# One kernel for masked graph attention and two mixing layers: the instruction lists of all five engines written anew

**Trace summary.** How to read it: one execution, slowest core, us unless ns; L and a number is a source line. 1 busy time by engine, 2 the same in 40 slices (tenths; PEclk the granted TensorE clock), 3 DMA queues, 4 the chain that set the end, 5 groups by cost and what they waited for, 6 DMA issues and landing times.

```text
span 283.6 us, 7390 instructions; the slowest of 8 cores (279.5 to 283.6 us)
## 1 busy us (share of the span) xinstructions
PE 265.4 (94%) x2611; PEld 169.4 (60%) x2611; DVE 243.7 (86%) x675; ACT 180.6 (64%) x432; POOL 175.6 (62%) x218
## 2 busy tenths in 40 slices
...
GB/s 154 320 295 48 2 6 165 2 15 191 41 284 185 186 2 74 39 127 62 146 7 37 113 59 161 84 39 124 139 1 2 48 101 3 0 0 60 77 125 111
DMA packets 51716, 25.77 MB, mean 91 GB/s; under 512 B 43104, under 2 KB 49504, under 8 KB 51552
## 3 DMA queue, kind: packets, MB, share of 16 engines
...
...
## 4 chain that ended last, share of the span: by engine, by line
PE 82%; DVE 6%; DMA 4%; POOL 3%; issue 2%; ACT 1%; SPq 0%; DVEq 0%; ACTq 0%
PE ps L558 35%; PE ps L564 15%; PE ps L659 11%; PE ps L632 7%; PE ps L674 6%; PE ps L619 5%; DMA wt<-nat 2%; DMA x_res<-in_x 2%; PE ps L607 1%; PE ps L683 1%; PE ps L625 1%; DVE xn L897 1%; DVE ln_st L872 1%; POOL wd L536 1%; DVE xn L893 1%
## 5 line engine op out<-in xcount | busy, mean ns | idle before, releaser
L703 ACT ACTIVATE sp<-sp,neg_max 128x512 f32<-128x512 f32 x96 | 69.2, 727 | 7.1 <-DVE neg_max L841 6.9
L558 PE MATMUL ps<-w,ht 128*128 128x384 f16 x432 | 73.5, 326 | 0.0
L841 DVE CUSTOM_DVE_ANT_0 sp<-ps,maskb 128x512 f32<-128x512 f32 x96 | 63.5, 685 | 6.6 <-PE ps L674 2.9
L558 PEld LDWEIGHTS ps<-w,ht 128*128 128x128 f16 x432 | 42.0, 98 | 26.8 <-issue 0.6
L1123 POOL TENSOR_TENSOR w<-hf,w 128x384 f16<-128x384 f32 x32 | 31.0, 974 | 37.5 <-ACT w L794 37.3
L564 PE MATMUL ps<-ident,sp 128*128 128x128 f32 x288 | 39.1, 280 | 0.0
L564 PEld LDWEIGHTS ps<-ident,sp 128*128 128x128 f32 x288 | 32.3, 142 | 7.0 <-issue 3.5
L719 ACT ACTIVATE pt<-ps 128x512 f32<-128x512 f32 x58 | 32.7, 600 | 1.8 <-PE ps L564 1.5
L1127 POOL TENSOR_TENSOR nat<-sp,nat 128x512 f16<-128x512 f32 x24 | 27.6, 1167 | 8.3 <-ACT nat L710 8.3
L659 PE MATMUL ps<-w,wt 128*128 128x384 f16 x144 | 27.0, 333 | 0.6 <-issue 0.5
L769 ACT ACTIVATE ht<-ps 128x384 f16<-128x384 f32 x16 | 7.5, 490 | 28.1 <-PE ps L564 28.1
(11 more groups left out here) (100 smaller groups left out, 508.3 us busy)
## 6 DMA issues: line engine op xcount, KB each, us to landing
...
```

What stands on the lines that cost most here:

```text
L558: last = nc.tensor.matmul(dst, left(c, a), right(c, b), start=(n == 0), stop=(n == len(terms) - 1))
L703: nc.scalar.activation(sp[:, r, :], sp[:, r, :], ACT.Exp, bias=neg_max[:, n:n + 1], scale=-1.0, accum_out=z_att[:, n:n + 1]).then_inc(expe ...
L841: nc.vector.tensor_tensor_reduce(sp[:, r, :], ps[:, SCORE_BANKS[n % G], :], maskb[:, t, :], -SCORE_SCALE, BIG, ALU.add, ALU.min, neg_max[: ...
```

**Starting point.**

| | us |
|---|---|
| time before, median of 3 (lowest to highest) | 284.56 (284.06 to 284.67) |
| the profiled execution, first to last instruction on the slowest core | 283.6 |
| TensorE (PE) busy | 265.4 (94%) |
| VectorE (DVE) busy | 243.7 (86%) |
| ScalarE (ACT) busy | 180.6 (64%) |
| GpSimd (POOL) busy | 175.6 (62%) |
| share of PE in the chain that ended last | 82% |

**Computes.**

```python
def _layernorm(x, axis=-1, eps=1e-05):
    m = jnp.mean(x, axis=axis, keepdims=True)
    v = jnp.var(x, axis=axis, keepdims=True)
    return (x - m) / jnp.sqrt(v + eps)

# the first layer: B, N, D, H = graphs, 512, 384, 12; HD = 32
    q = _split_heads(input_graph @ Wq + bq)
    k = _split_heads(input_graph @ Wk + bk)
    v = _split_heads(input_graph @ Wv + bv)
    scores = jnp.einsum('bhqd,bhkd->bhqk', q, k) / jnp.sqrt(jnp.asarray(HD, input_graph.dtype))
    adj_e = adj[:, None, :, :]
    scores = scores + beta * adj_e
    scores = jnp.where(adj_e > 0, scores, jnp.asarray(-9000000000000000.0, scores.dtype))
    probs = jax.nn.softmax(scores, axis=-1)
    out = jnp.einsum('bhqk,bhkd->bhqd', probs, v)

# the second: two layers, weights and rows of each
    def layer(h, params):
        wl, b_l, ws, b_s, wr, b_r, g, beta = params
        u = jnp.einsum('bid,bjd->bij', h, h) / temper
        a = jax.nn.softmax(u, axis=-1)
        delta = a * adjacency_matrix
        attn = delta / (jnp.sum(delta, axis=-1, keepdims=True) + 1e-10)
        hl = h @ wl.T + b_l
        hs = h @ ws.T + b_s
        hr = h @ wr.T + b_r
        diag_a = jnp.diagonal(attn, axis1=1, axis2=2)
        ctx = jnp.einsum('bij,bjd->bid', attn * upper, hl) + diag_a[..., None] * hs + jnp.einsum('bij,bjd->bid', attn * lower, hr)
        mean = ctx.mean(-1, keepdims=True)
        var = ctx.var(-1, keepdims=True)
        o = (ctx - mean) / jnp.sqrt(var + LN_EPS) * g + beta
        return (jax.nn.relu(o), None)

h = jnp.maximum(_layernorm(x, axis=-1), 0.0)
x = x + _L0_gnn_ref(h, adj, ...)      # attention masked by adj
h = jnp.maximum(_layernorm(x, axis=-1), 0.0)
x = x + _L1_gnn_ref(h, adj, ...)      # two mixing layers
return x                              # (16, 512, 384)
```

**Change tried.** No piece of work is added or dropped but dummy matmuls: `WARM_FIRST`, `WARM_TURNS` and `WARM_FOLD` go from 12, (0, 2, 7, 3), 4 to 8, (0, 2, 2, 2), 2. Slots, lags and the bank ring by estimated times are replaced by one explicit list for each engine, which now also hold the score groups (sc), the masked scores (ms) and the exponentials (xp), and by a string of bank numbers in TensorE's order. A bank that held scores is taken after the last unit of that bank is masked, where it was after all units; one that held a transposed unit is taken after the engine that copied this unit, where it was after both. In the head VectorE puts a norm after the second, third and fourth moments; the value weights are loaded ahead of the second half of the first query and key columns, and the second graph ahead of the first mask; values come ahead of the first score group. The diff, with the lists cut:

```diff
-AHEAD = 2
-EXP_AHEAD = 0
-
-WARM_FIRST, WARM_TURNS, WARM_FOLD = 12, (0, 2, 7, 3), 4
...
-put("hb", 0, -436.98)
-put("hm", 0, -499.84, -464.95, -377.14, -375.66)
-put("hr", 0, -518.49, -492.52)
-put("hv", 0, -527.34)
-put("hw", 0, -587.46, -566.64)
-put("la", 0, -594.2, -593.55, -585.36, -544.06, 51.86, 52.96, 52.96, 55.61, 71.16, 71.68, 72.76, 72.76, 94.71,
...
-put("wl", 0, -415.8, -336.54, -324.44, -310.83, -216.46, -169.37, first=3)
-put("wm", 0, -350.83, -265.73)
-put("wm", 0, 5.48, 19.26, 28.72, 35.39, 41.19, 57.03, first=3)
-put("wr", 0, -201.05, -51.72)
-put("wt", 0, 61.54, 62.4, 62.63, 65.69, 80.27, 81.56, 85.32, 85.59)
-put("wv", 0, -327.96)
-put("x1", 0, -494.39)
...
-def lag(engine, kind, b):
-
-    return round(100 * LAGS.get(engine, {}).get(kind, (0, 0))[b])
-
-
-def in_slots(engine):
-
-    def at(w):
-        return SLOTS[w] + lag(engine, w[0], w[1])
-
-    out = {}
-    for w in sorted(SLOTS, key=lambda w: (at(w), w)):
-        if engine != "pe" or w[0] in PER and not is_crossed(*w):
-            n, rest = divmod(at(w), 100)
-            out.setdefault((n, rest >= 50), []).append(w)
+
+WARM_FIRST, WARM_TURNS, WARM_FOLD = 8, (0, 2, 2, 2), 2
+
+def listed(text):
+    out = []
+    for token in text.split():
+        kind, b, span = token.split(".")
+        first, _, last = span.partition("-")
+        out += [(kind, int(b), k) for k in range(int(first), int(last or first) + 1)]
     return out
 
 
+PE_ORDER = """
+    h1.0.0-3 qk.0.0-1 v.0.0-1 sc.0.0 qk.0.2-3 tu.0.0-1 sc.0.1 qk.0.4 tu.0.2 v.0.2 sc.0.2 tu.0.3-5 v.0.3 tu.0.6-7
+    sc.0.3 tu.0.8-9 pv.0.0-1 tu.0.10 ot.0.0-1 tu.0.11-12 sc.0.4 tu.0.13-14 qk.0.5 tu.0.15 sc.0.5 pv.0.2
+    tu.0.16-18 ot.0.2 tu.0.19 pv.0.3-4 ot.0.3 h1.1.0-3 sc.0.6 tu.0.20-23 qk.1.0 tu.0.24-25 sc.0.7 pv.0.5 tu.0.26
+    qk.1.1 tu.0.27 sc.0.8 tu.0.28-30 qk.1.2 ot.0.4-5 tu.0.31-33 sc.0.9 pv.0.6-7 tu.0.34-37 ot.0.6 sc.0.10 ot.0.7
+    tu.0.38 qk.1.3 tu.0.39-41 sc.0.11 pv.0.8-9 tu.0.42-43 ot.0.8 sc.1.0 v.1.0 tu.0.44 pv.0.10 ot.0.9 tu.0.45-47
+    ot.0.10 sc.1.1 pv.0.11 v.1.1 ot.0.11 v.1.2 qk.1.4 xt.0.0 v.1.3 sc.1.2 tu.1.4 pr.0.0 tu.1.5 pr.0.1 xt.0.1
+    qk.1.5 xt.0.2-3 sc.1.3 tu.1.6-7 u.0.0-2 tu.1.12 u.0.3 pr.0.2-4 sc.1.4 pv.1.0-1 pr.0.5 tu.1.13-14 pr.0.6-9
+    ot.1.0 pr.0.10-11 ot.1.1 tu.1.15 sc.1.5 pv.1.2 cx.0.0 ot.1.2 cx.0.1-2 sc.1.6 tu.1.20-21 cx.0.3 xt.0.4
+    pv.1.3-4 tu.1.22-23 pr.0.12-13 xt.0.5-7 sc.1.7 pr.0.14 ot.1.3 u.0.4-5 ot.1.4 u.0.6 sc.1.8 u.0.7 tu.1.28-31
+    pv.1.5 pr.0.15-19 sc.1.9 pr.0.20-22 pv.1.6-7 sc.1.10 ot.1.5 tu.1.36-38 ot.1.6 pr.0.23 tu.1.39 ot.1.7 sc.1.11
+    cx.0.4-5 pv.1.8-9 ot.1.8 cx.0.6 ot.1.9 tu.1.44-47 cx.0.7 xt.1.0 pv.1.10-11 ot.1.10 xt.1.1 pr.1.0 ot.1.11
+    pr.1.1-4 xt.1.2-3 pr.1.5 u.1.0-3 pr.1.6-11 cx.1.0-2 xt.1.4 cx.1.3 pr.1.12 xt.1.5 pr.1.13-14 xt.1.6-7 pr.1.15
+    u.1.4-7 pr.1.16-23 cx.1.4-7
+"""
+
+PE_BANKS = """
+    23672367 23672367 32672362 73627623 76267236 72637263 72637267 26732673 27327326 73236273 27627362 76276267
+    23762732 76327326 37263263 76326372 63762376 23762376 23762362 37623762 37623623 67236726 37263270 16435270
+    14635270 46137523 70461237 50461237 50461320 47561320 4756
+"""
+
+ACT_ORDER = """
+    h1.0.0 wm.0.0 h1.0.1 wm.0.1 h1.0.2 co.0.0 h1.0.3 qk.0.0-1 wr.0.0-1 xp.0.0-2 qk.0.2-3 xp.0.3 tu.0.0-1 wm.0.3
+    qk.0.4 tu.0.2 xp.0.4-8 tu.0.3 tu.0.5 xp.0.9-11 tu.0.6 tu.0.8-9 xp.0.12 pv.0.0-1 xp.0.13-14 tu.0.10-12
...
+DVE_ORDER = """
+    la.0.0-1 lb.0.0 la.0.2 lb.0.1 la.0.3 wm.0.0 lb.0.2 h1.0.0 lb.0.3 h1.0.1-2 wm.0.1 h1.0.3 la.1.0-2 qk.0.0-1
+    wr.0.0-1 ms.0.0-2 v.0.0-1 ms.0.3 qk.0.2-3 la.1.3 ms.0.4-7 qk.0.4 v.0.2 ms.0.8-9 lb.1.0 ms.0.10-11 tu.0.4
+    v.0.3 tu.0.7 ms.0.12-15 ot.0.0-1 wm.0.4 ms.0.16-19 tu.0.13 tu.0.15 qk.0.5 ms.0.20-22 tu.0.18-19 ot.0.2
+    lb.1.1-3 ot.0.3 ms.0.23 h1.1.0-3 ms.0.24-27 tu.0.23 wm.0.6 ms.0.28-31 tu.0.26 qk.1.0-1 ms.0.32-35 ot.0.4-5
+    tu.0.31 wm.0.7 ms.0.36-37 qk.1.2 ms.0.38-39 tu.0.35 ot.0.6-7 ms.0.40-43 tu.0.39 qk.1.3 ms.0.44-47 mk.1.1
+    ms.1.0-1 ot.0.8 tu.0.44 ms.1.2 ot.0.9 ms.1.3 ot.0.10 la.0.4-6 v.1.0 lb.0.4 ot.0.11 ms.1.4-5 v.1.1 la.0.7
...
+    la.1.14 lb.1.13 cx.1.7 la.1.15 lb.1.14 fo.1.1-2 lb.1.15 fo.1.3
+"""
+POOL_ORDER = """
+    la.0.0-3 wv.0.0 mk.0.0-2 la.1.0 mk.0.3 la.1.1 wm.0.3 ot.0.0 wm.0.4 la.1.2 ot.0.1 la.1.3 wm.0.5-6 ot.0.2-4
+    wm.0.7 ot.0.5-7 mk.1.0 mk.1.2 ot.0.8-10 la.0.4-6 ot.0.11 tu.1.0-3 la.0.7 mk.1.3 wm.0.8 vs.1.0-2 tu.1.8
...
+SP_ORDER = """
+    hw.0.0 hv.0.0 hw.0.1 x1.0.0 hm.0.0 hr.0.0-1 hm.0.1-3 hb.0.0 wl.0.3-8 rw.0.0 tu.1.0 ad.0.0 tu.1.1-3 tu.1.8-11
+    wt.0.0-3 tu.1.16-19 tu.1.24-27 tu.1.32 wt.0.4-5 tu.1.33 wt.0.6 tu.1.34-35 ad.1.0 wt.0.7 tu.1.40-43 wt.1.0-7
+"""
+
+ORDER = {"pe": listed(PE_ORDER), "act": listed(ACT_ORDER), "dve": listed(DVE_ORDER), "pool": listed(POOL_ORDER),
+         "sp": listed(SP_ORDER)}
 def place_banks():
 
-    table, ring = {}, {b: None for b in SIDE_BANKS}
-    tail = False
-    for w in sorted((w for w in SLOTS if w[0] in PER and not is_crossed(*w)), key=lambda w: (SLOTS[w], w)):
-        if not tail and SLOTS[w] >= 100 * (B * UNITS + 1):
-
-            tail = True
-            ring |= {b: "scores" for b in SCORE_BANKS}
-        bank = min(ring, key=lambda x: (free_from(ring[x]), x))
-        table[w] = (bank, ring[bank])
-        ring[bank] = w
+    table, before = {}, {b: "scores" if b in SCORE_BANKS else None for b in range(8)}
+    pieces = [w for w in ORDER["pe"] if w[0] != "sc"]
+    for w, digit in zip(pieces, "".join(PE_BANKS.split())):
+        bank = int(digit)
+        table[w] = (bank, before[bank])
+        before[bank] = w
     return table
 
 
-def free_from(before):
-
-    if before is None:
-        return -100000
-    return 100 * B * UNITS if before == "scores" else SLOTS[before] + round(100 * HELD[before[0]])
-
-
 def place_natural():
 
-    order = sorted((w for w in SLOTS if is_crossed(*w)), key=lambda w: (SLOTS[w] + lag("sp", w[0], w[1]), w))
+    order = [w for w in ORDER["sp"] if is_crossed(*w)]
     return {w: (i % NAT_RING, i // NAT_RING) for i, w in enumerate(order)}
 
 
-def arrange():
-    global ORDER, BANKS, NATURAL, SLOT_RANGE
-    ORDER = {engine: in_slots(engine) for engine in ("pe", "act", "dve", "pool", "sp")}
-    every = [n for order in ORDER.values() for n, _ in order]
-    SLOT_RANGE = range(min(every), max(max(every), B * UNITS + 1) + 1)
-    BANKS = place_banks()
-    NATURAL = place_natural()
-
-
-arrange()
+BANKS, NATURAL = place_banks(), place_natural()
 
 
...
 
                 bank, before = BANKS[kind, b, k]
                 if before == "scores":
-                    pe.wait_ge(masked, B * UNITS)
+                    pe.wait_ge(masked, B * UNITS - G + SCORE_BANKS.index(bank) + 1)
                 elif before and before[0] == "tu":
-                    wait_taken(pe, before[1], before[2])
+                    vector = taken_by_vector(before[1], before[2])
+                    pe.wait_ge(pt_ready[vector], takes(before[1], before[2], vector))
                 elif before:
                     pe.wait_ge(emptied[before[0]], turned_to(*before))
                 return ps[:, bank, :]
@@ -565,6 +509,8 @@
                 return last
 
             def piece(kind, b, k):
+                if kind == "sc":
+                    return group_scores(b, G * k)
                 if (kind, b) == ("h1", 0):
                     warm(WARM_TURNS[k])
                 elif (kind, b, k) == ("qk", 0, 0):
@@ -687,12 +633,8 @@
             pe.wait_ge(tri_made, 2)
             warm(WARM_FIRST)
             pe.wait_ge(made, 4)
-            for n in SLOT_RANGE:
-                if 0 <= n + AHEAD < B * UNITS and (n + AHEAD) % G == 0:
-                    group_scores(*divmod(n + AHEAD, UNITS))
-                for late in range(2):
-                    for s in ORDER["pe"].get((n, bool(late)), ()):
-                        piece(*s)
+            for s in ORDER["pe"]:
+                piece(*s)
 
 
         @block.scalar
@@ -704,7 +646,9 @@
                                      accum_out=z_att[:, n:n + 1]).then_inc(exped, 1)
 
             def step(kind, b, k):
-                if kind == "tu" and is_crossed(kind, b, k):
+                if kind == "xp":
+                    exps(b, k)
+                elif kind == "tu" and is_crossed(kind, b, k):
                     act.wait_ge(exped, UNITS * b + k + 1)
                     wait_natural(act, kind, b, k)
                     nc.scalar.activation(natural(kind, b, k)[:, 0:N], sp[:, (UNITS * b + k) % SP_RING, :],
@@ -816,12 +760,8 @@
                 nc.scalar.dma_start(x_res[:, 0, t, :], by_tile(x, 0)[:, t, :]).then_inc(x_loaded[t], 16)
             nc.scalar.dma_start(col_t[:, :, :], cols).then_inc(const_dma, 16)
             nc.scalar.dma_start(beta_t[:, 0:1], beta).then_inc(const_dma, 16)
-            for n in SLOT_RANGE:
-                if 0 <= n + EXP_AHEAD < B * UNITS:
-                    exps(*divmod(n + EXP_AHEAD, UNITS))
-                for late in range(2):
-                    for s in ORDER["act"].get((n, bool(late)), ()):
```

(75 more changed lines are left out.)

15 lines of the change are left out of this document (8 added, 7 removed), and 11 rows, old and new, of the table LAGS.

**Predicted.** The prediction took the head to be bound by loads, VectorE and dummy matmuls together, with TensorE and ScalarE near full after it. Minus 1.6 us (head) and minus 0.6 us (bank waits, lists) gave 282.4 us, range 279.0 to 286.0.

**Effect.** Run time went up by 1.1%.

| | before | after |
|---|---|---|
| time, median of 6 (lowest to highest), us | 284.48 (283.42 to 284.82) | 288.07 (285.65 to 290.28) |
| ratio to before, 95% interval | | 1.0113 (1.0083 to 1.0143) |
| the profiled execution: slowest core's span, us | 283.6 | 285.9 |
| the same: fastest core's span, us | 279.5 | 278.5 |
| TensorE instructions, matmuls and as many weight loads | 2,611 | 2,599 |

What follows compares the result with a forecast made beforehand.

Steps and rivals of the forecast that it cites:

- two gains: Whole kernel: minus 1.6 us in the head and minus 0.6 us for bank waits and new lists together, giving 282.4 us.
- The head's gain of 1.6 us: Head: norm between moments at about 6 us, eight of sixteen dummies gone; first products near 12.0 us instead of 13.52.
- After that TensorE and ScalarE are both near full, so the earlier start should be carried through.: After the head: TensorE 29.77 and ScalarE 29.38 us of 30 busy, so the head's gain holds; little gained inside.
- The 0.6 us for exact bank waits and for a wait of 2.1 us on ScalarE's copy: TensorE's bank waits: earlier release, and new lists may remove part of a 2.1 us wait; 0.6 us credited for both.
- The rival of misplaced entries: Crowded middle: engines stand on misplaced list entries, two waits like the 2.1 us one beyond head's gain; 286.5 us; slower 0.25.
- The rival that TensorE stays at its slower pace for want of dummies: Head: TensorE stays at 0.43 us per dummy against 0.24, first product loses some 2 us; no separate chance, slower 0.25.

**Why the prediction was wrong.**

The kernel was forecast at 282.4 us, from two gains, and it took 288.1 us, a ratio of 1.0113 (1.0083 to 1.0143).

**The main cause.** The change takes 12 dummy matmuls and their 12 weight loads out of the beginning of TensorE's program, and everything behind them sits 24 instructions nearer the front. TensorE's program comes by DMA in packets of 16 KB (inferred from their number and their step with TensorE), and two of these now fall into other transfers. One, needed at about 70 us in the weighting of the values, went behind a load of 1,920 KB, which takes 9.4 to 13.3 us and which the new lists had also moved, from about 80 us to 62 us; TensorE then stood 0.3 to 3.4 us on six of eight cores. The other went behind the start of a transposing DMA at about 253 us instead of ahead of it; this transfer landed after 3.3 to 5.3 us where it took 3.1 us before, GpSimd's work behind it came late, and TensorE's wait for it grew from 0.9 us to 1.0 to 3.0 us. After the longer of such waits the granted clock of that core mostly fell to half (0.50, 1.2 GHz) for some microseconds: in the change and three variants of it with this late packet, after 13 of the 22 waits of 2.2 us or more at this place, and after none of the 10 of 1.6 us or less; what decides between cores with the same wait is open. Which core is hit varies, but the time is that of the slowest of eight: 16 of 40 core spans had a mean clock below 0.987 and took 284.2 us, the others 280.7 us; of the kernel before 13 of 360 were below it.

Shown: with the first eight dummies cut into twenty of 204 columns, so with the same columns and 24 instructions more, both waits were back to their old sizes on all cores (none, and 0.9 us), the clock did not fall at 260 to 268 us on any of them, and the kernel took 283.8 us, a ratio of 0.9983 (0.9942 to 1.0024). That packets of instructions are the link between the two is read from their times; the effect of the 24 instructions is what was tried. With the full dummies of before the ratio was 0.9982 (0.9946 to 1.0019). The two packets' shares are not parted: with the load of 1,920 KB held back the first wait was gone on all eight cores, and the kernel still took 289.6 us (1.0163, 1.0118 to 1.0208).

**The head's gain of 1.6 us.** The prediction counted it from an earlier first norm and from eight dummies less ahead of the first products. Right. First products were forecast near 12.0 us and start at 12.2 us in the mean of the cores (13.9 before); the first exponential was forecast 1.5 to 2 us sooner and comes 1.9 us sooner (22.2 against 24.1). And it can be carried through: with the instruction blocks back in place by the twenty narrow dummies, core spans with a mean clock of 0.987 or more average 279.2 us against 280.8 us for the kernel before, about 1.6 us less. The whole kernel does not show it (0.9983, 0.9942 to 1.0024): in its profiled execution three cores fell in the head.

**"After that TensorE and ScalarE are both near full, so the earlier start should be carried through."** This is the step that failed. In the window from 30 to 60 us both engines are as full after (29.89 and 29.07 us of 30), but in this kernel's lists the earlier start was lost again, to two waits that the lists do not show: one on no semaphore at all, and one for GpSimd's split behind a late transfer. I had sized the dummies by their time alone, 0.24 us each, and not by the instructions that they are.

**The 0.6 us for exact bank waits and for a wait of 2.1 us on ScalarE's copy.** The wait for ScalarE's copy is gone; before, it was 0.2 to 2.1 us on six of eight cores. On core 1, which had the 2.1 us and was the slowest of the profiled execution, the clock fell behind it (window, length, busy PE, PEld, DVE, ACT, POOL with counts, granted clock, DMA share, GB/s), so there it cost more than its length:

```profile
192.00:196.00 4.00, 4.00 (x19) 2.82 (x18) 3.22 (x10) 1.84 (x4) 3.43 (x5) 0.58 0.53 110
```

The bank waits were not undone by themselves, so what they and this wait gave stays open.

**The rival of misplaced entries, 286.5 us.** It had two waits of some 2 us in the crowded middle. Its size came nearer than my number, but its mechanism is not the main one. One entry of the head was misplaced: VectorE's part of the key weights stands ahead of the fourth hidden input. Over the change and the five variants of it that keep this order, 48 cores, it ended 0.4 us behind GpSimd's part of the value weights (2.37 us) on the 17 cores where GpSimd had started first, and so took up to 2.8 us; on the other 31 it took 0.55 to 1.13 us. With that entry and the loads put back the kernel still took 287.5 us (1.0099, 1.0067 to 1.0131), and its first exponentials were 1.6 us later.

**The rival that TensorE stays at its slower pace for want of dummies.** It was priced at 2 us for the first product. In the profiled execution of the change no core fell in the head. It does happen in kernels with this head: with the load of 1,920 KB held back, the profiled execution had two such cores, with the twenty narrow dummies three, and of the latter 12 of 80 core spans were below a clock of 0.987, at 281.6 us against 279.2. But more dummies did not prevent it (one core of eight fell with all dummies back, three with ten more ahead of the last layer's first product, and one in the kernel before); the waits there are for VectorE's norms and splits, up to 2.8 us over the kernels profiled, and the dummies do not stand at all of them.

**The cost of an instruction block.** The Trainium skill, "Runtime: NRT & Kernel Launch", section "Instruction fetch mechanics", has the program refilled in blocks of 16 KiB by the sequencer's own DMA queue, at a cost that is "mostly hidden". The trace agrees on the block, with 21 packets of 16 KB. It agrees on the cost where the packet goes ahead of the load of 1,920 KB, as no core waited there then; behind this load it cost up to 3.4 us, and the measurement decides.
